# A graph layer with a residual and a row norm: VectorE turns every third tile of the first stage, and its transpose moves to the end of its step

## The edit

`TURNED` names the places, of six, at which tiles ahead of `SWITCH` go the way of the later ones: with (2, 5) it is every third tile, 81 of the first 244. For them TensorE's six transposes are left out, z is made two tiles ahead in four passes instead of one, SyncE deals the pieces out, and VectorE turns them. And in VectorE's step the transpose of tile t + 1 comes last, behind the adding up of tile t - 2, the scan and the mean. The second part acts on all turned tiles, those from 244 on too.

```diff
-TURNED = ()
+TURNED = (2, 5)
@@ step of VectorE
                 if by_blocks(t + 2):
                     make_z(t + 2)
-                if by_blocks(t + 1):
-                    turn(t + 1)
                 if (t - 2).exists(TILES):
                     add_up(t - 2)
                 for j in scanned(t):
                     scan(j)
                 if (t - 2).exists(TILES):
                     mean(t - 2)
+                if by_blocks(t + 1):
+                    turn(t + 1)
```

## The program it belongs to

```python
x: (50000, 768) f32; src, dst: (25000,) int32, sorted by dst; W: (768, 768); b: (768,)

loop = jnp.arange(n)
src = jnp.concatenate([edge_index[0], loop])
dst = jnp.concatenate([edge_index[1], loop])
deg = segment_sum(jnp.ones_like(dst), dst, num_segments=n)
norm = rsqrt(deg)[src] * rsqrt(deg)[dst]
h = x @ W
out = segment_sum(h[src] * norm[:, None], dst, num_segments=n)
x = _layernorm(x + out + b, axis=-1)
```

## The kernel as it stood

| what | value |
|---|---|
| time, median of 3 | 2746.6 us (2746.06 to 2748.24) |
| profiled execution: time, span | 2750.51 us, 2748.7 us |
| PE busy | 2689.7 us, 98% |
| DVE busy | 2297.9 us, 84% |
| ACT busy | 1434.2 us, 52% |
| POOL busy | 1063.9 us, 39% |
| granted TensorE clock | 0.991 |
| chain that ended last | PE 94%, DVE 1% |

### Its profile

One profiled execution on the slowest core, in us unless ns is written; L12 is line 12 of the kernel. 1 busy time (PEld: TensorE's weight loads), 2 busy tenths in 40 slices (PEclk: granted clock), 3 DMA queues, 4 the chain that ended last, 5 costly groups with the idle time before them and its releaser, 6 DMA issues.

```text
span 2748.7 us, 50011 instructions
## 1 busy us (share of the span) xinstructions
PE 2689.7 (98%) x13404; PEld 2223.3 (81%) x13404; DVE 2297.9 (84%) x4625; ACT 1434.2 (52%) x2418; POOL 1063.9 (39%) x1197
## 2 busy tenths in 40 slices
PE   8499999999999999999999999999999999999998
PEld 2388888888888888888888888888888888888887
DVE  8677777777777877777787777799999999999997
ACT  9355555555555555555555555554444444444444
POOL 4655445454554554555454445421111111111110
PEclk9799999999999999999999999999999999999999
DMA  5577777777777777777765555577767777677775
GB/s 179 174 257 251 248 248 245 248 248 250 250 250 245 247 248 247 250 248 239 231 210 197 192 192 194 195 231 211 213 209 214 213 213 210 214 211 211 208 210 149
DMA packets 298577, 611.65 MB, mean 223 GB/s; under 512 B 59100, under 2 KB 134617, under 8 KB 298514
## 3 DMA queue, kind: packets, MB, share of 16 engines
q1 hardware_dynamic: 181458, 319.44, 34.0%
q10 hardware_dynamic: 56976, 153.63, 18.7%
q0 software_dynamic: 60096, 138.08, 18.0%
HBM read 411.76 MB, written 254.67 MB: 242 GB/s over the span
## 4 chain that ended last, share of the span: by engine, by line
PE 94%; DVE 1%; issue 0%; DMA 0%; POOL 0%; ACT 0%; ACTq 0%; POOLq 0%; DVEq 0%
PE o_ps L942 39%; PE o_ps L944 20%; PE o_ps L947 20%; PE o_ps L948 10%; PE z_ps L932 6%; DVE yo_t L820 0%; DVE z_t L795 0%; DMA window_sums<-a_t 0%; DMA h_w<-source_weight,source_ring 0%; DVE z_ps L805 0%; DVE a_t L779 0%; DVE yo_t L823 0%; POOL h_w L419 0%; ACT yo_t L565 0%; POOL h_t L413 0%
## 5 line engine op out<-in xcount | busy, mean ns | idle before, releaser
L942 PE MATMUL o_ps<-w_parts,zh_t 128*128 128x512 f32 x4692 | 1497.0, 400 | 1.2 <-DVE yo_t L823 1.1
L942 PEld LDWEIGHTS o_ps<-w_parts,zh_t 128*128 128x128 f32 x4692 | 854.3, 188 | 185.3 <-issue 2.3
L548 ACT CAST zh_t<-z_ps 128x768 fp32r<-128x768 f32 x391 | 313.0, 801 | 1238.5 <-PE z_ps L932 768.4
L944 PE MATMUL o_ps<-w_parts,zh_t 128*128 128x512 f32 x2346 | 928.4, 396 | 0.0
L947 PE MATMUL o_ps<-w_parts,zl_t 128*128 128x512 f32 x2346 | 840.7, 394 | 0.0
L445 POOL DMA_INDIRECT g_t<-window_sums,sum_ring x391 | 410.8, 1051 | 1073.2 <-issue 380.8
L811 DVE TENSOR_TENSOR zl_t<-z_ps,zh_t 128x768 fp32r<-128x768 f32 x391 | 374.4, 957 | 355.3 <-ACT zh_t L548 353.2
L948 PE MATMUL o_ps<-w_parts,zl_t 128*128 128x256 f32 x2346 | 656.1, 280 | 0.0
L944 PEld LDWEIGHTS o_ps<-w_parts,zh_t 128*128 128x128 f32 x2346 | 441.2, 188 | 109.7
L947 PEld LDWEIGHTS o_ps<-w_parts,zl_t 128*128 128x128 f32 x2346 | 440.0, 188 | 105.5
L948 PEld LDWEIGHTS o_ps<-w_parts,zl_t 128*128 128x128 f32 x2346 | 441.0, 188 | 18.1
(11 more groups left out here) (103 smaller groups left out, 1185.0 us busy)
## 6 DMA issues: line engine op xcount, KB each, us to landing
x_t<-in_x_dram SPq DMA_DIRECT2D x343, 384.0 KB, 3.8
out_dram<-yo_t ACTq DMA_DIRECT2D x343, 384.0 KB
window_sums<-a_t SPq DMA_DIRECT2D x256, 384.0 KB, 3.2
pieces_t<-z_t SPq DMA_DIRECT2D x588, 96.0 KB, 3.1
x_t<-in_x_dram SPq DMA_DIRECT2D x48, 336.0 KB, 3.7
out_dram<-yo_t ACTq DMA_DIRECT2D x48, 336.0 KB
g_t<-window_sums,sum_ring POOLq DMA_INDIRECT x391, 4.3
h_t<-in_x_dram,source_ring POOLq DMA_INDIRECT x256
```

The lines of the kernel that those rows point to most:

```text
L942: nc.tensor.matmul(wide, zh_t[:, k, c, :], part[:, c, 0:WIDE], start=(c == 0 and part is w_hi), stop=False)
L944: nc.tensor.matmul(both, zh_t[:, k, c, :], w_parts[:, c, :, WIDE:D], start=(c == 0), stop=False)
```

## Expected

TensorE was taken to set the pace in both stages before the change; 2746.6 - 53 (turned tiles) + 54 (a 6.67 us ring above TensorE's 6.30 behind tile 244) gave about 2748 us, range 2732 to 2766 us.

## Timing with the edit

New time over old: 1.0082, so slower.

The changed kernel takes 2771.0 us (median of 3, 2770.88 to 2771.37) against 2746.6 us: a ratio of 1.0082, 95% interval 1.0069 to 1.0095. It is slower by 24 us, and lies above the range. The profiled execution took 2770.88 us, that of before 2750.51, so the two traces differ by 20.4 us.

The account below looks back on a forecast made before the run.

Parts of the forecast that it names:

- what a turned tile saves: First stage: each tile turned by VectorE saves TensorE 0.66 us; 81 more turned, 53 us less.
- the ring: Behind tile 244: low part, z, passes, mean, transpose, ScalarE's copy in a loop of 6.67 us against TensorE's 6.30; 54 us more.
- The two handovers: Behind tile 244: the handovers between engines within the loop of waits, estimated at some 0.10 us together.
- a way to slower: Handovers of 0.2 us each, or pieces delaying transposes: 6.8 us or more per step, about 2768 us; chance of slower 0.40.
- nearly the whole saving: First stage: nearly all of the 53 us expected, as z is made two tiles ahead though pieces raise DMA.

## Afterwards

### Why the prediction was wrong

**The outcome and its main cause.** The kernel became slower by 24 us (2746.6 to 2771.0), where no change was forecast, 2748 us in a range of 2732 to 2766. The main cause is the late place of the transpose in the stage behind tile 244, where every tile is turned by VectorE. There VectorE's low part of a tile, its z for a later tile, its two passes out of PSUM, the bias pass, the mean, its transpose of the next tile and ScalarE's copy of that, which the next low part waits for, form a ring of 6.77 us, and TensorE's own work is 6.30 us per tile. Over 145 tiles that cost 70 us, against 54 us gained by turning 81 more tiles in the first stage. With the new place alone, and no tile added, the kernel took 2813.6 us. With the late place in the first stage and the old one in the second it took 2703.1 us.

**Right: what a turned tile saves.** The forecast said that TensorE sets the pace in the first stage, that each tile without its six transposes on TensorE saves 0.66 us, and 81 of them 53 us. Between tiles 3 and 243 the trace gained 54.3 us, and in the window from 1000 to 1500 us TensorE had no gap. Four DMAs deal a turned tile's pieces out ahead of the 0.98 us transpose, and when they land decided below how early it can run. The Trainium skill's page "VectorE: DVE Perf Modes", section "The three transpose paths", says that VectorE's transpose covers blocks of 32x32 only; that fits the dealing out in this kernel.

**The step that failed: the size of the ring.** The forecast named the ring and put it at 6.67 us from rows of the kernel before, so 146 x 0.37 = 54 us. The trace shows 6.77 us, and 70 us. This is the term that was mis-sized, by 16 us. Nearly all of the 0.10 us lies in one part of the sum: the stretch from the first pass out of PSUM to the transpose was put in at 2.60 us and took 2.70 on the mean of the steps between 2000 and 2600 us (2.64 and 2.74 in two neighbouring ones). The 2.60 was read from a single step of the kernel before. The two handovers came out as forecast: 0.07 us behind the transpose and 0.04 behind the copy on the mean, where 0.10 was put in for both. When two terms of some 50 us stand against each other, 0.1 us in a ring that is gone round 146 times decides the sign. The forecast had a way to slower near the measured time, 2768 us, but for reasons that did not happen: no handover cost 0.2 us, and VectorE never waited for pieces behind 1800 us of the trace. Its sum was also off, as two handovers of 0.2 us instead of 0.05 make 6.97 us and about 2792 us, not 6.8 us and 2768. And 2768 us lay outside the range that the forecast gave.

**The ring is what costs, not the delay as such.** With only the mean behind the transpose the ring was 6.52 us and the kernel took 2732.5 us. With the bias pass there too, and the transpose still behind the passes out of PSUM, TensorE set the pace again and the kernel took 2699.9 us. A cost in proportion to the delay would have left it at about 2743 us. In the one kernel whose ring is shorter than TensorE's 6.30 us its length cost nothing; above that each 0.1 us cost about 15 us.

**Missed: the start.** The sum had no term for the first tiles. A turned tile's z is made two tiles ahead, and for tile 2 VectorE stood idle for 6.3 us in front of it, with two scans behind it in its program; that the gathered sums had not landed is inferred. The changed kernel lay 6.4 us behind at tile 3. With tiles 2 and 5 left to TensorE it was 0.7 us there and the kernel took 2762.4 us, 9 us less by the medians and 5 us less by the traces. Kernels with the same program at the start lie about 3 us apart at tile 3, so some of this can be chance.

**Right by luck: the saving of the first stage.** The forecast counted nearly the whole saving since z is made two tiles ahead, and gave the late place no part in it. That reason was wrong. With the added tiles and the transpose at its old place the kernel took 2796.8 us: in the trace the old place comes 4.7 us behind the end of z, the pieces land after 7.2 us, and VectorE waited 2.4 us per turned tile. The late place comes 8.2 us behind and waits for nearly nothing (1.2 us in a window of 500 us). So the same move is worth over 80 us in the first stage (54.3 us gained instead of 30.5 lost, by the traces) and costs 70 us in the second. The parts of the change don't add: the tiles alone cost 49 us, the place alone 65 us, and both together 24 us.

**What the sum comes to.** In the traces: 6.4 us at the start, -54.3 us in the first stage, +69.6 us in the second, -1.2 us at the end, together 20.4 us before rounding. Against the forecast's -53 and +54 the 16 us of the ring and the 6 us of the start are nearly the whole miss of 23 us. The medians differ by 24.4 us, as the profiled execution of the kernel before took 3.9 us more than its median.

### What to carry to other kernels

For an in-order engine with a dependent partner, write down every ring (this engine, the other one, back to this one) and compare its length with the bottleneck's work per tile; busy shares don't show it, for here VectorE was busy for 88% and TensorE for 97% of the window in the second stage, and the ring through VectorE and ScalarE set the pace. Where a small excess decides, take the parts of a ring as means over many steps. A wait on a transfer that the program puts early in a step stops all that stands behind it, and one put late can close a ring: so compare where the data lands with both places, stage by stage, since one move can be right in one stage and wrong in the next. The Trainium skill's page "Perfetto Trace Analysis", section "Optimization Strategy", says that a kernel can have several regimes and that the gaps are to be looked for within the regime of interest; the runs here agree, with the place chosen by stage 2703.1 us against 2746.6 and 2771.0.

### What the runs showed of the hardware that was not expected

- A one-column operation behind an accumulating pass cost more than its 0.15 us: with it ahead of the transpose, the transpose started 0.29 us (in the next step 0.19 us) after the accumulator read began, and without it at the same time as that read. On the mean of the steps between 2000 and 2600 us the difference was 0.25 us.
- TensorE's busy time hides a slow period. With the mean behind the transpose, window 2300 to 2600 reads 299.51 us busy of 300, yet only 1383 matmuls passed against 1432 before. The count of instructions in the window shows 300 x 30 / 1383 = 6.51 us per tile, the busy time did not show it:

```profile
2300.00:2600.00 300.00, 299.51 (x1383) 239.85 (x1383) 267.59 (x599) 135.71 (x231) 49.05 (x61) 1.00 0.70 205
```
